# Attention with the scores transposed: keys on the partitions, the running maximum taken over ScalarE's copies of the scores in SBUF

## The chip, the core and the metric

The kernel runs on one core of a Trainium2 chip. The metric is the device time of one execution in microseconds (us); the time of a kernel is the median over its runs.

## What is computed

Four sequences of 1024 tokens of 512 features pass one pre-normalised transformer layer: attention with 8 heads of 64, then a gated feed-forward network whose weights are packed in four bits. Cut to the attention, which alone is changed:

```python
def _L0_attn_ref(x, Wq, bq, Wk, bk, Wv, bv, Wo, bo):     # x: layernorm of the input
    q, k, v = (to_heads(t) for t in (x @ Wq + bq, x @ Wk + bk, x @ Wv + bv))
    scores = jnp.einsum('bdsh,bdth->bdst', q, k) / SCALE  # SCALE = sqrt(8)
    weights = jax.nn.softmax(scores, axis=-1)
    feats = jnp.einsum('bdst,bdth->bdsh', weights, v)
    feats = feats.transpose(0, 2, 1, 3).reshape(B, S, F)
    return feats @ Wo + bo
...
x = x + _L0_attn_ref(_layernorm(x), ...)
x = x + _L0_ffn_ref(_layernorm(x), ...)                   # silu(gate) * up, down, RMS norm
```

All of it is float32 and the softmax subtracts each row's maximum.

## The kernel before

The program has three blocks one after the other: a preparation (the packed weights are decoded and stored), the attention, and the feed-forward network (FFN). The attention takes the four batch rows in turn; a row has 4 pairs of heads. Every engine has its own list of instructions, written out by hand, and the lists meet at semaphores; an engine does its list in order.

A row has 64 units, each one tile of 128 queries of one head against all 1024 keys, the queries on the partitions. `scores` makes a unit's scores in PSUM with four fp32r matmuls (the head's keys are split into a high and a low part, and the queries' high and low parts are stacked on the 128 partitions). VectorE takes the negative maximum of each query straight from PSUM (L753). ScalarE does the exponential from PSUM with that maximum as its bias and sums each row in the same instruction (L591). TensorE transposes the unit's eight 128x128 tiles (L868, two units behind, `LAG`), and ScalarE (L551) and VectorE (L701) copy one half each to SBUF as `probsT`. Every four units the product with the values follows (`pv`, L817, the two heads on the two halves of the output partitions), with two transposes that spread the reciprocal of the sums (L822). In between stand the "fillers" of `attention_schedule`: the projections of queries and keys for the next pair (`qk`), of the values (`v`), and the transposes of the next row's input (`xt`). All of these share two banks of PSUM in turn (`general_psum`, class `Ring`); `emptied` tells that a bank was read. Splitting queries and keys costs VectorE the casts of L648 and GpSimd the subtractions of L476. A row ends with a tail: the output projection per tile (`wo`), residual and statistics on VectorE, the scale on GpSimd (L485, L488), the normalisation on ScalarE (L558), the transpose (`x1t`, L856) and the stores.

Of the kernel before, what the change touches and what calls it, by code (L numbers as in the profile page):

```python
# [7 lines left out]
P = 128  # L8
# [3 lines left out]
KT = F // P  # L12
# [8 lines left out]
UNITS = PAIRS * ST * 2  # L21
PV_UNITS = 4
LAG = 2
# [6 lines left out]
XT_UNITS = (43, 45, 46, 47, 49, 50, 51, 52)  # L30
# [20 lines left out]
def attention_schedule(last):  # L51

    filler = {g: [] for g in range(UNITS)}
    for i in range(EARLY_V, ST):
        filler[i - EARLY_V].append(("v", i))
    for c in range(UNITS // PV_UNITS - 1):
        filler[PV_UNITS * c + PV_UNITS + LAG + 1].append(("pv", c))
    per_pair = UNITS // PAIRS
    for p in range(PAIRS - 1 if last else PAIRS):  # L60

        for n, u in enumerate(((5, 8, 9, 12), (1, 5, 8, 12), (1, 4, 6, 9), (0, 6, 9, 13))[p]):
            filler[per_pair * p + u].append(("qk", (p + 1) % PAIRS, n))
    if not last:
        for i in range(ST):
            filler[XT_UNITS[i]].insert(0, ("xt", i))

    tail = []  # L70
    for i in range(ST + 2):
        if i == 2:
            tail.append(("pv", UNITS // PV_UNITS - 1))
        if i < ST:
            tail.append(("wo", i))
        elif not last:
            tail.append(("v", i - ST))
        if i >= 2:
            tail.append(("x1t", i - 2))
    return filler, tail  # L80
# [189 lines left out]
def build_attention(nc, x, x_first, featsT, Wq, Wk, Wv, bv, Wo, bo, ident, consts_of, bq_scaled, minus_half,  # L270
# [4 lines left out]
    PER_PAIR = UNITS // PAIRS  # L275
    PV_CHUNKS = UNITS // PV_UNITS
    PV_TOKENS = PV_UNITS // 2 * P
# [3 lines left out]
    body, last_row = (Ring([u for g in range(UNITS) for u in filler[g]] + [u for u in tail if u[0] != "x1t"], 2)  # L281
                      for filler, tail in (schedule, last_schedule))
    assert first.total % 2 == 0 and body.total % 2 == 0

    qk_order = {u: n for n, u in enumerate(u for g in range(UNITS) for u in schedule[0][g] if u[0] == "qk")}
    PROBS = 4

    ctx = ExitStack()
    with ctx:
# [4 lines left out]
        probs = late("probs", [P, PROBS, SEQ])  # L294
        probsT = late("probsT", [P, 2, ST, 2, PV_TOKENS])
        late_parts = [late(n, [P, 2, SEQ], f32r) for n in ("q_parts1", "k_high1", "k_low1")]
# [8 lines left out]
        xn = sb("xn", [P, 2, F])  # L305
        xnT = sb("xnT", [P, KT, SEQ])
        qk_full = sb("qk_full", [P, 2, NC])

        q_parts, k_high, k_low = ([sb(name + "0", [P, 2, SEQ], f32r), late_parts[n]]
# [1035 lines left out]
```

## Time and profile before

| what | us |
|---|---|
| median of 3 runs (1919.71 to 1920.84) | 1920.32 |
| the profiled execution, its own time | 1919.4 |
| its span, first to last instruction | 1917.6 |
| TensorE busy over the span | 1762.1 (92%) |
| VectorE busy | 1315.6 (69%) |
| ScalarE busy | 1036.7 (54%) |
| GpSimd busy | 828.2 (43%) |
| preparation, up to the first scores | 79.1 |
| the four rows of the attention | 314.3, 313.8, 310.2, 279.8 |
| from the last transpose of the attention to the end | 620.4 |

The profile is of one execution; its span leaves out 1.8 us around the instructions. Busy time is a union, so instructions of one engine that overlap count once. The last row is shorter since it projects nothing for a next row.

### The profile page before, as it was taken

The page shows a single profiled execution, that of the slowest core. Times are in us where ns is not written, and L with a number is a line of the kernel's source. Part 1 is how long each engine was busy: PE and PEld are TensorE (multiplying, and loading weights), DVE is VectorE, ACT ScalarE, POOL GpSimd, SP SyncE. Part 2 cuts the span into 40 slices and gives each one's busy share as a digit, 9 for nine tenths or more (in the row PEclk, how much of TensorE's full clock was granted, in tenths as well). Part 3 has the DMA queues.
Part 4 walks back from the last instruction along what each step waited for, and adds up shares of the span by engine and source line. Part 5 has one row for each costly group of instructions (what it writes and reads, how often), then busy time and mean ns, then how long its engine had stood idle before and what let it go on. Part 6 is the DMA issues. An engine that isn't in the chain of part 4 may idle for free. (4 is left out here: it accounts for less than half of the span.)

```text
span 1917.6 us, 28251 instructions
## 1 busy us (share of the span) xinstructions
PE 1762.1 (92%) x8902; PEld 1185.5 (62%) x8902; DVE 1315.6 (69%) x2003; ACT 1036.7 (54%) x1811; POOL 828.2 (43%) x647
## 2 busy tenths in 40 slices
PE   2899999999998999999999999996999999999995
PEld 2466666556666646666655666754767667667663
DVE  6356666546666645666554666754998998999996
ACT  2235555324555423555533555634778777777775
POOL 0322322403231321332140322123988988988986
PEclk7999999999999999999999999997999999999998
DMA  8100010420001050000032000048102202202101
GB/s 297 72 17 18 12 28 6 127 67 17 17 12 28 16 173 12 23 12 24 11 104 72 1 1 1 1 127 328 45 17 71 87 16 71 87 11 77 44 11 55
DMA packets 74268, 106.40 MB, mean 55 GB/s; under 512 B 7458, under 2 KB 40746, under 8 KB 73258
## 3 DMA queue, kind: packets, MB, share of 16 engines
q1 hardware_dynamic: 74154, 104.95, 16.6%
q8 instruction: 64, 1.05, 0.2%
q14 instruction: 50, 0.41, 0.1%
HBM read 62.72 MB, written 42.21 MB: 55 GB/s over the span
## 5 line engine op out<-in xcount | busy, mean ns | idle before, releaser
L591 ACT ACTIVATE probs<-score_psum,neg_max 128x1024 f32<-128x1024 f32 x256 | 285.2, 1114 | 352.3 <-DVE neg_max L753 339.8
L1289 PE MATMUL ffn_psum<-x_parts,w 128*128 (+1 forms) x1408 | 360.4, 401 | 35.3 <-DMA x_parts<-x_parts_scratch 14.9
L753 DVE TENSOR_REDUCE neg_max<-score_psum 128x1 f32<-128x1024 f32 x256 | 312.4, 1220 | 34.1 <-PE score_psum L845 33.0
L1289 PEld LDWEIGHTS ffn_psum<-x_parts,w 128*128 128x128 f32 x1408 | 257.7, 189 | 124.3 <-DVE part L1230 25.7
L476 POOL TENSOR_TENSOR q_parts<-qk_full,q_parts 64x512 fp32r<-64x512 f32 x64 | 81.4, 1271 | 552.7 <-DVE q_parts L648 550.2
L1110 POOL TENSOR_TENSOR gate_up_sum<-part 128x512 f32<-128x512 f32 x176 | 269.5, 1533 | 94.0 <-DVE part L1230 93.2
L701 DVE COPY probsT<-transpose_psum 128x512 f32<-128x512 f32 x256 | 175.5, 685 | 182.8 <-PE transpose_psum L868 181.7
L868 PE MATMUL transpose_psum<-ident,probs 128*128 128x128 f32 x2048 | 267.3, 273 | 20.1 <-ACT probsT L551 18.2
L1230 DVE SCALAR_TENSOR_TENSOR part<-ffn_psum,consts,part 128x512 f32<-128x512 f32 x352 | 248.1, 741 | 53.1 <-PE ffn_psum L1289 26.1
L868 PEld LDWEIGHTS transpose_psum<-ident,probs 128*128 128x128 f32 x2048 | 234.6, 140 | 79.4 <-issue 56.4
L476 POOL TENSOR_TENSOR k_low<-qk_full,k_high 64x512 fp32r<-64x512 f32 x128 | 163.2, 1275 | 229.8 <-DVE k_high L648 222.3
L845 PE MATMUL score_psum<-k_high,q_parts 128*128 128x512 f32 x512 | 227.5, 444 | 17.6 <-POOL k_low L476 10.2
L1121 POOL TENSOR_TENSOR yT<-yT,down_part 128x512 f32<-128x512 f32 x160 | 238.4, 1509 | 5.0 <-ACT down_part L1162 5.0
L817 PE MATMUL general_psum<-probsT,v 128*64 128x256 f32 x2048 | 235.1, 382 | 4.7 <-ACT xnT L531 4.7
L1145 ACT ACTIVATE part<-ffn_psum,consts 128x512 f32<-128x512 f32 x352 | 217.5, 702 | 18.0 <-PE ffn_psum L1289 18.0
L551 ACT ACTIVATE probsT<-transpose_psum 128x512 f32<-128x512 f32 x256 | 152.4, 595 | 105.5 <-PE transpose_psum L868 103.8
L845 PE MATMUL score_psum<-k_low,q_parts 128*128 128x512 f32 x512 | 203.1, 397 | 0.0
L817 PEld LDWEIGHTS general_psum<-probsT,v 128*64 128x64 f32 x2048 | 141.5, 137 | 92.4 <-issue 22.4
L1297 PE MATMUL ffn_psum<-h_high,w 128*128 128x512 f32 x352 | 148.8, 423 | 15.9 <-DVE h_low L1203 12.6
L1297 PE MATMUL ffn_psum<-h_low,w 128*128 128x512 f32 x352 | 139.3, 396 | 0.0
L661 DVE TENSOR_TENSOR featsT<-general_psum,recip_cols 128x256 f32<-128x256 f32 x64 | 27.2, 425 | 143.1 <-ACT recip_cols L544 143.1
L807 PE MATMUL general_psum<-wv,xnT 128*128 128x512 f32 x256 | 117.5, 603 | 0.0
(95 smaller groups left out, 2200.8 us busy)
## 6 DMA issues: line engine op xcount, KB each, us to landing
x_parts_scratch<-probs SPq DMA_DIRECT2D x64, 256.0 KB, 2.8
x_parts<-x_parts_scratch SPq DMA_DIRECT2D x7, 2048.0 KB, 7.8
x_in<-in_L_attn_x_dram SPq DMA_DIRECT2D x48, 256.0 KB, 2.6
ffn_values<-stage SPq DMA_DIRECT2D x33, 256.0 KB, 3.4
w<-ffn_values SPq DMA_DIRECT2D x11, 768.0 KB, 15.5
residual<-in_L_attn_x_dram SPq DMA_DIRECT2D x32, 256.0 KB, 2.8
x_scratch<-x_out SPq DMA_DIRECT2D x32, 256.0 KB, 2.1
residual<-x_scratch SPq DMA_DIRECT2D x8, 1024.0 KB, 5.3
```

The costliest lines, as they stand in the source:

```text
L476: nc.gpsimd.tensor_tensor(low[rows, h, tok], qk_full[own, n % 2, :], parts[own, h, tok].bitcast(f32), ALU.subtract).then_inc(low_ready, 1)
L591: nc.scalar.activation(probs[:, g % PROBS, :], score_psum[:, g % 2, :], ACT.Exp, bias=neg_max[:, g % PROBS, :], accum_out=sums[:, g // PV_ ...
L753: nc.vector.tensor_reduce(neg_max[:, g % PROBS, :], score_psum[:, g % 2, :], AX.X, ALU.max, negate=True).then_inc(max_ready, 1)
L817: nc.tensor.matmul(out_bank[h * HD:(h + 1) * HD, 0:PV_TOKENS], v[:, t, p * P + h * HD:p * P + (h + 1) * HD], probsT[:, c % 2, t, h, :], st ...
L845: last = nc.tensor.matmul(score_psum[:, g % 2, n * NC:(n + 1) * NC], q_parts[s][:, h, st * P:(st + 1) * P], k_part[s][:, h, n * NC:(n + 1) ...
L868: last = nc.tensor.transpose(transpose_psum[:, n, k * P:(k + 1) * P], probs[:, g % PROBS, t * P:(t + 1) * P], ident[:])
L1110: nc.gpsimd.tensor_tensor(gate_up_sum[:, s, which, :], part[:, s, 2 * which, :], part[:, s, 2 * which + 1, :], ALU.add).then_inc((gate_sum ...
L1121: nc.gpsimd.tensor_tensor(yT[:, j, :], yT[:, j, :], down_slot(i, j), ALU.add).then_inc(y_added, 1)
L1145: nc.scalar.activation(part[:, s, n // 2, :], psum[:, bank, :], ACT.Copy, scale=group_scale(use)).then_inc(emptied[bank], 1)
L1230: nc.vector.scalar_tensor_tensor(part[:, s, n // 2, :], psum[:, bank, :], group_scale(use), part[:, s, n // 2, :], ALU.mult, ALU.add).then ...
L1289: last = nc.tensor.matmul(psum[:, bank, :], w[:, i, which * KT + k, :], x_part(ph.chunk_of(use), part, k), start=part == 0, stop=part == 1)
L1297: last = nc.tensor.matmul(psum[:, bank, :], w[:, i, 2 * KT + j, :], moving[:, i % SLOTS, :], start=moving is h_high, stop=moving is h_low)
```

## The change

The unit is turned round. A row now has 8 blocks (a pair of heads and one half of the queries, 512), and a block has 8 units, each a tile of 128 keys against those 512 queries for both heads: 128 partitions by 1024 columns, as before, but with the keys on the partitions, so that the exponentials already stand as the product with the values wants them. The splits into high and low parts, the transposes of the probabilities and their two copies, and the maximum from PSUM are gone. In their place, per unit:

- `scores`: one float32 matmul per head over 64 rows, the heads on rows 0 to 63 and 64 to 127.
- `copy_scores` on ScalarE: the scores from PSUM to `probs` in SBUF.
- `running_max` on VectorE: the elementwise maximum of that copy and `run_max`, both in SBUF (7 per block).
- `subtract_max` on VectorE: one block later, the copy plus the spread negative maximum (PSUM), in place.
- `exponentials` on ScalarE, in place, SBUF to SBUF.
- `part_sums` on GpSimd: the sum of the block's eight tiles, 128x1024 each, in SBUF (7 per block).

And per block: `transpose_max` (8 transposes), `negative_max` (VectorE), `spread_max` (8 small matmuls), the product with the values in two halves, and `sum` (two matmuls with ones, whose reciprocal VectorE takes over 512 columns). The units go in pairs through every engine's list. The buffers of the tail become four deep (`XN`).

```diff
-PV_UNITS = 4
-LAG = 2
+HALVES = SEQ // NC
+BLOCKS = PAIRS * HALVES
+UNITS = BLOCKS * ST
...
+QK_UNITS = ((2, 4, 10, 12), (18, 20, 26, 28), (34, 36, 37, 42), (50, 58, 60, 61))
+V_UNITS = (0, 1, 3, 5, 6, 7)
...
+    for c in range(BLOCKS - 2):
+        filler[ST * (c + 2)] += [("pv", c, 1), ("sum", c)]
...
+    for c in range(BLOCKS - 1):
+        filler[ST * (c + 1) + ST - 1].append(("pv", c, 0))
+
+    tail = [("pv", BLOCKS - 2, 1), ("sum", BLOCKS - 2), ("spread", BLOCKS - 1)] + [("wo", i) for i in range(4)]
+    tail += [("pv", BLOCKS - 1, 0), ("pv", BLOCKS - 1, 1), ("sum", BLOCKS - 1), ("x1t", 0), ("x1t", 1)]
...
+                        pool.wait_ge(part_sum_step, before)
+                        nc.gpsimd.tensor_tensor(part_sum[:], part_sum[:], probs[:, c % 2, t], ALU.add
+                                                ).then_inc(part_sum_step, 1)
...
+                c = BLOCKS - 1
+                for i in range(XN):
+                    part_sums(c, b, (1, ) if i == 0 else (2 * i, 2 * i + 1))
+                    scale_of_x1(i, b)
...
+            def copy_scores(g, b):
+                c, t = g // ST, g % ST
+                act.wait_ge(scores_done, b * (2 * UNITS) + 2 * (g + 1))
...
+                nc.scalar.activation(probs[:, c % 2, t], score_psum[:, g % 2], ACT.Copy).then_inc(raw_done, 1)
+
+            def exponentials(c, t, b):
+                act.wait_ge(add_done, b * UNITS + (c * ST + t + 1))
+                nc.scalar.activation(probs[:, c % 2, t], probs[:, c % 2, t], ACT.Exp).then_inc(exp_done, 1)
...
+                for g in range(0, UNITS, 2):
+                    copy_scores(g, b)
+                    copy_scores(g + 1, b)
...
+                    if g >= ST:
+                        for t in (g % ST, g % ST + 1):
+                            exponentials(g // ST - 1, t, b)
...
+            def running_max(g, b):
+                c, t = g // ST, g % ST
+                dve.wait_ge(raw_done, b * UNITS + (2 + g + 1))
...
+                nc.vector.tensor_tensor(run_max[:], probs[:, c % 2, t], before, ALU.max).then_inc(max_done, 1)
...
+                nc.vector.tensor_tensor(probs[:, c % 2, t], probs[:, c % 2, t], max_psum[:], ALU.add
+                                        ).then_inc(add_done, 1)
...
+                    nc.vector.reciprocal(recip[:], general_psum[:, bank, :]).then_inc(emptied[bank], 1)
...
+                for g in range(0, UNITS, 2):
+                    c, t = g // ST, g % ST
+                    if t:
+                        running_max(g, b)
+                    running_max(g + 1, b)
+                    if c:
+                        subtract_max(c - 1, t, b)
+                        subtract_max(c - 1, t + 1, b)
+                    if t == ST - 2:
+                        negative_max(c, b)
...
+                for h in range(2):
+                    rows = slice(h * HD, (h + 1) * HD)
+                    nc.tensor.matmul(score_psum[:, g % 2, h, :], kT[rows, p % 2, t * P:(t + 1) * P],
+                                     qT[rows, p % 2, tok], start=True, stop=True).then_inc(scores_done, 1)
+
+            def transpose_max(c, b):
+                pe.wait_ge(max_done, b * (BLOCKS * MAXES) + (1 + (c + 1) * MAXES))
+                if c:
+                    pe.wait_ge(add_done, b * UNITS + c * ST)
...
+                for g in range(0, UNITS, 2):
+                    c, t = g // ST, g % ST
+                    scores(g, b)
+                    scores(g + 1, b)
+                    if c and t == 0:
+                        spread_max(c - 1, b)
+                    for use in filler[g] + filler[g + 1]:
...
+                        project(use, b)
+                    if t == ST - 2:
+                        transpose_max(c, b)
```

What stands in the lists, at the three places that the prediction speaks of. ScalarE before, in the first pair of heads: a row's exponential from PSUM (L591), then the copy of a half unit of transposed probabilities (L551).

```order
L551 ACTIVATE probsT<-transpose_psum 128x4x128 [waits transposed]
L586 REGISTER_ALU
L590 REGISTER_ALU [waits max_ready]
L591 ACTIVATE probs,sums<-score_psum,neg_max 128x1024 [waits transposed]
L550 REGISTER_ALU
```

ScalarE now, in the second block of a row (L558 is `copy_scores`, L562 `exponentials`, L542 a projection's copy).

```order
L558 ACTIVATE probs<-score_psum 128x1024 [waits part_sum_step,values_done,scores_done]
L561 REGISTER_ALU
L562 ACTIVATE probs<-probs 128x1024 [waits add_done]
L561 REGISTER_ALU
L562 ACTIVATE probs<-probs 128x1024 [waits add_done]
L534 REGISTER_ALU
L542 ACTIVATE kT<-general_psum,consts 128x512 [waits general_done]
L548 REGISTER_ALU
```

The exponentials, which waited for a maximum of their own unit, now wait for the subtractions (`add_done`) and stand between the copies of one pair of units and those of the next.

VectorE before, in the same stretch: a unit's maximum from PSUM (L753) and the copy of its other half (L701).

```order
L752 REGISTER_ALU
L753 TENSOR_REDUCE neg_max<-score_psum 128x1 [waits scores_done]
L700 REGISTER_ALU
L701 COPY probsT<-transpose_psum 128x4x128 [waits transposed]
L707 RECIPROCAL recip<-sums 128x4 [waits exp_done]
```

VectorE now, one pair of units of the second block (L658 is `running_max`, L669 `subtract_max`).

```order
L656 REGISTER_ALU [waits raw_done]
L658 TENSOR_TENSOR run_max<-probs,run_max 128x1024 [waits max_done]
L651 REGISTER_ALU
L656 REGISTER_ALU [waits raw_done]
L658 TENSOR_TENSOR run_max<-probs,run_max 128x1024 [waits max_done]
L669 TENSOR_TENSOR probs<-probs,max_psum 128x1024 x2
```

Both maxima of a pair, which wait for ScalarE's copies (`raw_done`), stand ahead of both subtractions, which read no copy of that pair.

TensorE before, one unit of the first pair of heads: scores (L845), a filler, and the transposes of an earlier unit (L868).

```order
L842 REGISTER_ALU
L845 MATMUL score_psum<-k_high,q_parts 128x512
L845 MATMUL score_psum<-k_low,q_parts 128x512
L845 MATMUL score_psum<-k_high,q_parts 128x512
L845 MATMUL score_psum<-k_low,q_parts 128x512
L807 MATMUL general_psum<-wv,xnT 128x512 x4
L868 MATMUL transpose_psum<-ident,probs 128x128 x8
```

TensorE now, at the border of the second and third block (L830 is `pv`, L877 `transpose_max`, L866 `scores`, L886 `spread_max`, L839 `sum`).

```order
L830 MATMUL general_psum<-probs,v 64x512 x8
L870 REGISTER_ALU
L877 MATMUL max_psum<-ident,run_max 128x128 x8
L863 REGISTER_ALU
L866 MATMUL score_psum<-qT,kT 128x512 x2
L863 REGISTER_ALU
L866 MATMUL score_psum<-qT,kT 128x512 x2
L882 REGISTER_ALU
L886 MATMUL max_psum<-ident,neg_max 128x128 x8
L830 MATMUL general_psum<-probs,v 64x512 x8
L839 MATMUL general_psum<-part_sum,ones 64x512 x2
```

The next block's first scores and the spread maximum stand behind the transposes of the maximum, which wait for the last subtraction of the block before.

## Rows read from the trace of the kernel before

**Rows 1.** Stretches: four rows of attention, then the rest. Columns: stretch, length, busy (instructions) of each engine.

```profile
core 0: us, PE busy (x) PEld busy (x) DVE busy (x) ACT busy (x) POOL busy (x), PEclk, DMA share, GB/s
79.10:393.40 314.30, 300.97 (x1632) 194.77 (x1633) 187.76 (x306) 142.66 (x248) 79.08 (x74) 0.99 0.13 37
393.40:707.20 313.80, 300.76 (x1632) 194.61 (x1632) 187.79 (x306) 142.67 (x248) 79.09 (x74) 0.99 0.14 41
...
1017.40:1297.20 279.80, 274.41 (x1555) 181.62 (x1553) 168.23 (x267) 137.15 (x236) 61.89 (x60) 1.00 0.10 29
1297.20:1917.60 620.40, 546.13 (x2240) 396.29 (x2240) 544.04 (x746) 453.22 (x802) 510.88 (x344) 0.97 0.19 70
```

**Rows 2.** Groups by line, second row: busy us, mean ns, idle before and releaser.

```profile
L753 DVE TENSOR_REDUCE neg_max<-score_psum 128x1 f32<-128x1024 f32 x64 | 78.1, 1221 | 8.5 <-PE score_psum L845 8.2
L591 ACT ACTIVATE probs<-score_psum,neg_max 128x1024 f32<-128x1024 f32 x64 | 71.3, 1114 | 94.1 <-DVE neg_max L753 90.1 <-PE transpose_psum L868 4.0
L701 DVE COPY probsT<-transpose_psum 128x512 f32<-128x512 f32 x64 | 43.9, 686 | 48.9 <-PE transpose_psum L868 48.6
L551 ACT ACTIVATE probsT<-transpose_psum 128x512 f32<-128x512 f32 x64 | 38.1, 595 | 25.3 <-PE transpose_psum L868 24.9
L516 POOL TENSOR_TENSOR residual<-residual,bo_rows 128x512 f32<-128x512 f32 x8 | 10.1, 1269 | 9.1 <-DMA residual<-in_L_attn_x_dram 8.9 <-POOL k_low L476 0.2
L558 ACT ACTIVATE xn<-x_out,x_shift,x_rstd 128x512 f32<-128x512 f32 x8 | 6.9, 862 | 19.3 <-POOL x_shift L488 19.3
L655 DVE TENSOR_TENSOR v<-general_psum,bv_rows 128x512 f32<-128x512 f32 x8 | 5.5, 692 | 16.5 <-PE general_psum L807 16.5
L485 POOL TENSOR_TENSOR x_rstd<-x_var_eps,minus_half 128x1 f32<-128x1 f32 x8 | 4.4, 551 | 11.7 <-DVE x_minus_mean L694 11.6
L707 DVE RECIPROCAL recip<-sums 128x4 f32<-128x4 f32 x16 | 2.7, 169 | 0.1
L488 POOL TENSOR_TENSOR x_shift<-x_minus_mean,x_rstd 128x1 f32<-128x1 f32 x8 | 1.5, 189 | 0.6
L692 DVE TENSOR_SCALAR x_var_eps<-x_mean_var 128x1 f32<-128x1 f32 x8 | 1.2, 154 | 0.3
```

**Rows 3.** The group of the FFN's silu, ScalarE from SBUF to SBUF.

```profile
L1153 ACT ACTIVATE silu<-gate_up_sum 128x512 f32<-128x512 f32 x88 | 55.7, 633 | 45.7 <-POOL gate_up_sum L1110 45.7
```

**Rows 4.** TensorE in order of time, first row: start, us, engine, line, what.

```profile
301.08 0.48 PE L845 MATMUL score_psum<-k_high,q_parts 128*128 128x512 f32 x1
...
301.87 0.39 PE L845 MATMUL score_psum<-k_low,q_parts 128*128 128x512 f32 x1
305.55 3.59 PE L801 MATMUL general_psum<-xnT,wq 128*128 128x512 f32 x8
308.98 1.04 PE L868 MATMUL transpose_psum<-ident,probs 128*128 128x128 f32 x8
310.87 3.67 PE L817 MATMUL general_psum<-probsT,v 128*64 128x256 f32 x32
```

**Rows 5.** In order of time, first row: from TensorE to VectorE to ScalarE.

```profile
310.98 1.23 DVE L753 TENSOR_REDUCE neg_max<-score_psum 128x1 f32<-128x1024 f32 x1 [0.23 <-PE score_psum L845]
312.31 1.11 ACT L591 ACTIVATE probs<-score_psum,neg_max 128x1024 f32<-128x1024 f32 x1 [1.88 <-DVE neg_max L753]
```

**Rows 6.** GpSimd and VectorE in order of time, in the FFN.

```profile
1420.37 1.30 POOL L1121 TENSOR_TENSOR yT<-yT,down_part 128x512 f32<-128x512 f32 x1
1420.51 1.71 DVE L1203 TENSOR_TENSOR h_low<-h,h_high 128x512 fp32r<-128x512 f32 x1
1421.62 1.74 POOL L1121 TENSOR_TENSOR yT<-yT,down_part 128x512 f32<-128x512 f32 x1
1423.46 0.68 DVE L1198 TENSOR_TENSOR h<-silu,gate_up_sum 128x512 f32<-128x512 f32 x1
```

**Rows 7.** Stretches of TensorE alone: length, busy, granted clock.

```profile
75.10:79.10 4.00, 0.01 (x1) 1.00 0.00 0
79.30:82.70 3.40, 3.40 (x7) 0.50 0.02 5
82.70:110.00 27.30, 27.30 (x92) 1.00 0.04 10
```

More of the change, by code:

```diff
@@ L444, in program @@
                         load_x(m, b)
+                parts = 0
                 for i in range(ST):
@@ L603, in program @@
+                for use in tail:
+                    if use[0] == "wo":
+                        i = use[1]
+                        if i < XN:
+                            for t in (2 * i, 2 * i + 1):
+                                exponentials(BLOCKS - 1, t, b)
+                        normalise_x1(i, b)
                     if use[0] == "x1t":
                         high_x1(use[1], b)
-                    if n and tail[n - 1][0] == "wo":
-                        normalise_x1(tail[n - 1][1], b)
@@ L782, in project @@
                 ring = ring_of(b)
-                bank = ring.bank[use]
+                kind = use[0]
+                bank = ring.bank["pv", use[1], 0] if kind == "pv" else ring.bank[use]
                 out_bank = general_psum[:, bank, :]
-                if b is not None:
+                if kind == "pv" and use[2]:
+                    pass
+                elif b is not None:
                     pe.wait_ge(emptied[bank], b * body.turns[0] + (first.turns[0] + ring.turn[use]))
@@ L825, in project @@
+                    last.then_inc(values_done, 1)
+                    return
+                elif kind == "sum":
+                    c = use[1]
+                    pe.wait_ge(part_sum_step, b * (BLOCKS * MAXES) + (1 + (c + 1) * MAXES))
+                    for h in range(2):
+                        last = nc.tensor.matmul(out_bank[h * HD:(h + 1) * HD, :], ones[:], part_sum[:, h, :],
+                                                start=True, stop=True)
                 elif kind == "wo":
@@ L849, in scores @@
-                last.then_inc(scores_done, 1)
+                c, t = g // ST, g % ST
+                p, tok = place(c)
+                if g == 0:
+                    for k in range(2):
+                        pe.wait_ge(emptied[k], b * body.turns[k] + first.turns[k])
+                elif t == 0 and c % HALVES == 0:
+                    keys = ("qk", p, 3)
+                    pe.wait_ge(emptied[ring_of(b).bank[keys]], empty(keys, b))
+                pe.wait_ge(raw_done, b * UNITS + (2 + g - 2 + 1))
@@ new lines, in spread_max @@
+            def spread_max(c, b):
+                pe.wait_ge(neg_max_ready, b * BLOCKS + (c + 1))
+                for h in range(2):
+                    for j in range(CT):
+                        n = h * CT + j
+                        last = nc.tensor.matmul(max_psum[:, h, j * P:(j + 1) * P],
+                                                neg_max[:, n:n + 1].to_broadcast([P, P]), ident[:], start=True,
+                                                stop=True)
+                last.then_inc(max_spread, 1)
```

477 lines of the change are left out of this document (208 added, 269 removed).

## The prediction

> **What bounds the kernel now.** I read the stretches of the four rows first [rows 1]: in a row of 313.8 us TensorE is busy 300.8 us, VectorE 187.8, ScalarE 142.7, GpSimd 79.1. TensorE waits for almost nothing, and the others wait for it or for one another: in the groups by line [rows 2] ScalarE's exponential (L591) idles 94.1 us a row, mostly for VectorE's maximum. So a row takes as long as TensorE's list. The order of time [rows 4] prices that list. A float32 product of 512 columns with 4 contraction tiles is 8 records in 3.59 us, 0.43 us apart. A unit's four fp32r score products start 0.26 us apart on average (0.79 us from first to last start). Eight transposes take 1.04 us. The 32 records of a product with the values (256 columns each, the two heads on two column halves) take 3.67 us, 0.115 us each, where 256 columns one after the other would take 0.215: the halves run side by side.
>
> **TensorE's list after the change.** Scores: 64 units, each two float32 products, four records. One after the other that is 4 x 0.43 = 1.72 us a unit, 110 us a row; with the two heads side by side on the two row halves 0.86 and 55. The rows show side by side for column halves only [rows 4]; I take it for row halves too, as the nearest row, and keep 1.72 as a rival. On this the Trainium skill, TensorEngine Tiling (Array Packing), Key Properties, says that tiles of 64 rows are independent and run matmuls in parallel; no row here shows it, and by it a unit costs 0.86 us, by the records in sequence 1.72. The rest: product with the values 8 x 6.9 = 55 (twice the columns of the 3.44 us that 32 records need), transposes of the maximum 8 x 1.04 = 8, its spread 8 x 2 x 1.04 = 17 (float32, two records each), sums 7, projections 32 x 3.44 = 110, the input's and output's transposes 10. Together 262 us against 300.8 busy now. If TensorE still set the time, the change would gain. It does not, by what follows.
>
> **What the new operations cost.** VectorE: 1024 against 512 columns is 1.221 against 0.686 (L753, L701), 0.535 more [rows 2]. A product of one SBUF and one PSUM operand over 512 takes 0.692 (L655), so a subtraction takes 1.23. Two SBUF operands over 512 take 0.68 undisturbed (L1198) [rows 6], so a running maximum takes 1.21. ScalarE: 1024 columns from PSUM take 1.114 (L591 against L551's 0.595 for 512) [rows 2], a copy 1.11; silu from SBUF takes 0.633 for 512 [rows 3], 0.04 more than L551, so an exponential in SBUF takes 1.15. GpSimd: 1.269 for 512 columns (L516), 0.189 for one (L488) [rows 2], so an addition over 1024 takes 2.35 if 0.19 is fixed, 2.54 if nothing is; I take 2.35. A hand-over between engines costs 0.1 (L753 ends at 312.21, L591 starts at 312.31) [rows 5], from TensorE 0.23.
>
> The reciprocal now covers 512 columns. L707 takes 0.169 us for 4 columns, L692 0.154 for 1 [rows 2]. If a column costs what any read costs, 512 take 0.69, as L655; if all 15 ns over L692 fall on three more columns, it is 5 ns a column and 2.7. I take 2.1, nearer to the upper end, as L707 is the row of this operation and is the slower one. 
>
> **The lock.** The rows of the FFN show the two engines excluding each other [rows 6]: GpSimd's L1121 runs from 1420.37 to 1421.67; VectorE's L1203, two SBUF operands, starts at 1420.51 and takes 1.71 instead of 0.68, ending 0.55 after GpSimd's; the next L1121 takes 1.74 instead of 1.30 since L1203 is in front of it. Now 7 running maxima and 7 GpSimd additions a block stand in this relation. Subtractions read PSUM with one SBUF operand and are free of it.
>
> **The chain of a pair.** Within a block the lists close a ring. ScalarE copies units g and g+1; VectorE takes two maxima and then subtracts twice; ScalarE does two exponentials; and only behind these stand the next copies, which the next maxima wait for. Without the lock: copy 1.11 + 0.1 + maxima 2.42 + subtractions 2.46 + 0.1 + second exponential 1.15 = 7.3 us a pair. With it, from the end of a first exponential: 0.1 + addition 2.35 + maximum (1.08 left behind the lock) + addition 2.35 + maximum 1.08 + subtraction 1.23 + 0.1 + exponential 1.15 = 9.4, and 9.5 with the small gaps between holders; whether the first maximum or the second addition goes first changes nothing. I take 9.5. What else stands in a pair (a projection's copy on ScalarE, statistics on VectorE) fits under GpSimd's additions. TensorE's share of a pair, 1.72 us of scores and up to 6.9 of fillers, is hidden.
>
> **A block.** From the last subtraction to the next block's first exponential: hand-over 0.15, transposes 1.04, first scores 0.86 + 0.23, two copies 2.2, the maximum behind the last addition (ends 4.9), subtraction, exponential: 8.5 at full clock. But in a block's last pair TensorE has 1.72 + 3.44 us of work in 9.5 and idles about 4. After 4.0 us of idling the granted clock was 0.50 (the 1.2 GHz level) for 3.4 us, then 1.00 [rows 7]; transposes and the first scores at half speed make it 10.8; I take 10.2. Then three pairs: the first has one addition fewer, but the reciprocal (2.1, then 0.69, behind the sum, 1.5 us after the first exponential) fills the same time: 9.5 each. Block: 10.2 + 28.5 = 38.7. A row: block 0, which subtracts nothing and is TensorE's own work, 8 x 0.86 + 8 projections x 3.44 = 34.4; block 1 (clock up, no reciprocal, one addition fewer) 8.3 + 8.4 + 19 = 35.7; six blocks x 38.7 = 232.2.
>
> **The tail.** From block 6's last subtraction: transposes 1.9 at half clock, values and sum 4.4, reciprocal and product 2.9, hand-overs: the first of the last block's subtractions starts at 10.1, its exponentials end at 13.8, the addition at 16.2, scale (0.55 + 0.19: L485, L488) and normalisation (0.86: L558) [rows 2] at 18. Three more rounds follow, because ScalarE's normalisation stands between exponentials and waits for GpSimd's scale behind two additions: 1.15 + 0.1 + 4.7 + 0.74 + 0.1 + 0.86 = 7.65 each. The last addition ends at 39.3, sum 41, reciprocal and product 44, then four output projections, two of values and six transposes, 6 x 3.44 + 6 x 0.44 = 23.3, and a hand-over: 68.
>
> **The sum.** Row: 34.4 + 35.7 + 232.2 + 68 = 370.3, against 313.8. Four rows 1481; add 7 us in each of the first three (GpSimd's powers and the normalisation, a two-port copy that waits for its additions), take 5 off the last. The first scores start at 76 instead of 79.1 (no split to wait for: the last weights' product ends at 75.1 [rows 7], its copy takes 0.69). Span: 76 + 1497 + 620.4 for the unchanged rest [rows 1] = 2193; 1.8 around it, and 0.9 from the profiled execution (1919.4) to the median (1920.3): **2195**. A measurement of this kernel tells about 0.2% from no change.
>
> Own range: reciprocal 0.69 or 2.7 (-33, +19), clock always up (-41), addition 2.54 (+32): 2120 to 2250.
>
> **Rivals.** The first: additions slip into the subtractions' time, because VectorE gets both maxima before GpSimd's second addition. A pair is 7.3 except where the reciprocal stands: block 34.3, block 1 30.2, a row 32 less: 2055. Against it: in [rows 6] whoever waits goes next, and the second maximum asks only when the first is done, later than GpSimd.
>
> The second: the scores run one after the other. Block 0 costs 6.9 more, a border 1.2, and in a block's first pair TensorE (scores 3.44, spread 1.9, values 3.44, sum 0.9) is late by 2: 29 a row, 2310. For it: no row shows row halves.
>
> The third, on the other side: TensorE stays the bound and the kernel gets faster. The engines' sums speak for it: 262 us for TensorE; for VectorE 56 x 1.21 + 64 x 1.23 = 147 and some 40 of what stays; for ScalarE 64 x 2.26 = 145 and some 25; for GpSimd 56 x 2.35 = 132 and some 18. If the pairs overlap as these sums allow, a row is 262 + the 13 that TensorE idles now = 275, the last 34 less: 1765. It decides where a pair is under 6.1 us: to end at 1297.2 as now, 1297.2 - 76 - 16 - 4 x (34.4 + 68) leaves 28.4 for each of 28 blocks, 18.2 of it for three pairs. The chain without any lock is 7.3, so this needs more overlap than the lists' order gives.
>
> **How the numbers follow.** Forecast 0.62, slipping additions 0.12, sequential scores 0.14, TensorE's bound 0.09, within 0.2% 0.02, the rest slower. The range reaches from below the slipping additions to above the sequential scores: 2000 to 2340. Faster 0.10, same 0.02, slower 0.88.
>
> **What the profile would show.** A TensorE busy far below 300 us a row with gaps of several us at L877 and L866; L658 well above 1.21 us in the mean, near 2; L480 near 2.4 to 3.5; ScalarE's L562 waiting for L669 and its L558 waiting for nothing. Score records of one unit starting in pairs would confirm the row halves; 0.43 apart throughout would not. It is wrong if L658 stays at 1.2 (no lock), if pairs come under 7 us, or if the reciprocal is at an end of its bounds.

## The result, and the profile after

| | us |
|---|---|
| before, median | 1920.32 |
| after, median of 3 runs (2248.89 to 2251.19) | 2249.57 |
| ratio | 1.172, 95% interval 1.170 to 1.174 |
| predicted | 2195, range 2000 to 2340 |

The kernel is slower by 329 us. The stretches of the profiled execution after answer to [rows 1]: the second and the fourth row of the attention, then the rest; the last two lines cut out of the first row its last six blocks and its tail. Columns: stretch, length, busy time (instructions) of each engine, granted clock of TensorE.

```profile
464.30:853.50 389.20, 300.52 (x1056) 127.78 (x1056) 251.43 (x226) 152.63 (x168) 151.26 (x82) 0.89 0.11 33
1241.20:1629.10 387.90, 279.72 (x976) 117.99 (x976) 235.67 (x198) 146.62 (x156) 151.09 (x80) 0.86 0.07 21
1629.10:2248.90 619.80, 546.25 (x2240) 396.55 (x2240) 543.99 (x746) 453.03 (x802) 510.67 (x344) 0.97 0.19 71
...
146.17:382.21 236.04, 178.30 (x681) 76.28 (x681) 172.74 (x128) 107.41 (x117) 106.38 (x48) 0.88 0.04 13
382.21:464.30 82.09, 64.77 (x192) 27.98 (x192) 37.91 (x62) 19.76 (x24) 31.82 (x29) 0.85 0.27 80
```

A row grows from 313.8 to 389.2 us, the rest does not change (620.4 to 619.8). TensorE is busy 300.5 us, which is no longer 96% of the row but 77%, and part of it at the lower clock. VectorE rises from 187.8 to 251.4 and GpSimd from 79.1 to 151.3, and neither is busy for the whole row: no engine is the bound. What bounds is the order in which they wait. The groups of the second row, which answer to [rows 2], name it (busy, mean ns of one, idle before and what ended it):

```profile
L480 POOL TENSOR_TENSOR part_sum<-part_sum,probs 128x1024 f32<-128x1024 f32 x48 | 114.8, 2393 | 113.0 <-ACT probs L562 111.1
L658 DVE TENSOR_TENSOR run_max<-probs,run_max 128x1024 f32<-128x1024 f32 x48 | 88.2, 1837 | 40.0 <-ACT probs L558 39.1
L669 DVE TENSOR_TENSOR probs<-probs,max_psum 128x1024 f32<-128x1024 f32 x64 | 75.0, 1213 | 0.0
L562 ACT ACTIVATE probs<-probs 128x1024 f32<-128x1024 f32 x64 | 67.3, 1055 | 126.2 <-DVE probs L669 124.1
L558 ACT ACTIVATE probs<-score_psum 128x1024 f32<-128x1024 f32 x64 | 62.1, 1020 | 53.2 <-PE score_psum L866 53.2
L877 PE MATMUL max_psum<-ident,run_max 128*128 128x128 f32 x64 | 13.8, 387 | 44.4 <-DVE probs L669 44.4
L683 DVE RECIPROCAL recip<-general_psum 128x512 f32<-128x512 f32 x8 | 26.9, 3358 | 25.0 <-PE general_psum L839 24.9
```

ScalarE's exponential waits 124 us a row for VectorE's subtraction, GpSimd's addition 111 us for the exponential, TensorE's transposes of the maximum 44 us for VectorE: a ring, that is, a circle of waits through the engines' lists. A subtraction of 1024 columns takes 1.21 us, a running maximum of as many 1.84. One pair of units in order of time:

```profile
635.28 2.19 ACT L562 ACTIVATE probs<-probs 128x1024 f32<-128x1024 f32 x2 [4.58 <-DVE probs L669]
636.50 4.78 POOL L480 TENSOR_TENSOR part_sum<-part_sum,probs 128x1024 f32<-128x1024 f32 x2 [4.72 <-ACT probs L562]
637.95 1.93 ACT L558 ACTIVATE probs<-score_psum 128x1024 f32<-128x1024 f32 x2
639.08 4.54 DVE L658 TENSOR_TENSOR run_max<-probs,run_max 128x1024 f32<-128x1024 f32 x2 [2.70 <-ACT probs L558]
643.54 2.34 DVE L669 TENSOR_TENSOR probs<-probs,max_psum 128x1024 f32<-128x1024 f32 x2
644.78 2.19 ACT L562 ACTIVATE probs<-probs 128x1024 f32<-128x1024 f32 x2 [4.91 <-DVE probs L669]
```

From exponential to exponential it is 9.50 us. The 4.78 us of GpSimd are two additions. The second begins at 638.93, the first maximum starts at 639.08 and takes 3.28 us in place of 1.22, ending 1.1 us after the addition does (641.27); the second maximum then takes 1.22. Together they take 4.54 us for what takes 2.4. This is the lock of the prediction. The copies stand behind the exponentials, the maxima behind the copies, the subtractions behind the maxima, and the next exponentials behind these.

### The profile page after: what moved, and what is told of

Same layout as the page of the kernel before. It is cut to its first block and busy times, and to the rows that moved or that the text cites. A ratio compares the mean times of both kernels' runs of the same rounds, so it can differ in the third digit from the quotient of the medians.

```text
span 2248.9 us, 23135 instructions
## 1 busy us (share of the span) xinstructions
PE 1763.2 (78%) x6598; PEld 921.3 (41%) x6598; DVE 1565.3 (70%) x1683; ACT 1075.8 (48%) x1491; POOL 1118.5 (50%) x680
## 5 line engine op out<-in xcount | busy, mean ns | idle before, releaser
L480 POOL TENSOR_TENSOR part_sum<-part_sum,probs 128x1024 f32<-128x1024 f32 x192 | 461.2, 2402 | 451.0 <-ACT probs L562 441.9
L562 ACT ACTIVATE probs<-probs 128x1024 f32<-128x1024 f32 x256 | 269.1, 1056 | 510.8 <-DVE probs L669 502.2
L658 DVE TENSOR_TENSOR run_max<-probs,run_max 128x1024 f32<-128x1024 f32 x192 | 352.9, 1838 | 163.9 <-ACT probs L558 159.0
L558 ACT ACTIVATE probs<-score_psum 128x1024 f32<-128x1024 f32 x256 | 248.6, 1020 | 222.8 <-PE score_psum L866 220.1
L866 PE MATMUL score_psum<-qT,kT 64*128 64x512 f32 x1024 | 290.0, 690 | 34.6 <-ACT probs L558 24.9
L669 DVE TENSOR_TENSOR probs<-probs,max_psum 128x1024 f32<-128x1024 f32 x256 | 300.0, 1213 | 0.0
L830 PE MATMUL general_psum<-probs,v 128*64 128x512 f32 x1024 | 259.2, 652 | 47.7 <-ACT xnT L537 21.6
L877 PE MATMUL max_psum<-ident,run_max 128*128 128x128 f32 x256 | 55.9, 392 | 197.2 <-DVE probs L669 197.2
L683 DVE RECIPROCAL recip<-general_psum 128x512 f32<-128x512 f32 x32 | 107.4, 3357 | 104.7 <-PE general_psum L839 104.5
L866 PEld LDWEIGHTS score_psum<-qT,kT 64*128 64x128 f32 x1024 | 98.9, 211 | 187.4 <-issue 140.7
L830 PEld LDWEIGHTS general_psum<-probs,v 128*64 128x64 f32 x1024 | 73.1, 148 | 205.1 <-issue 140.5
L848 PE MATMUL general_psum<-wo,featsT 128*128 128x512 f32 x256 | 127.0, 652 | 19.1 <-DVE featsT L686 19.1
L816 PE MATMUL general_psum<-xnT,wq 128*128 128x512 f32 x256 | 119.3, 610 | 25.9 <-DVE featsT L686 25.2
```

The costliest lines, as they stand in the source:

```text
L480: nc.gpsimd.tensor_tensor(part_sum[:], part_sum[:], probs[:, c % 2, t], ALU.add).then_inc(part_sum_step, 1)
L558: nc.scalar.activation(probs[:, c % 2, t], score_psum[:, g % 2], ACT.Copy).then_inc(raw_done, 1)
L562: nc.scalar.activation(probs[:, c % 2, t], probs[:, c % 2, t], ACT.Exp).then_inc(exp_done, 1)
L658: nc.vector.tensor_tensor(run_max[:], probs[:, c % 2, t], before, ALU.max).then_inc(max_done, 1)
L669: nc.vector.tensor_tensor(probs[:, c % 2, t], probs[:, c % 2, t], max_psum[:], ALU.add).then_inc(add_done, 1)
L830: last = nc.tensor.matmul(out_bank[h * HD:(h + 1) * HD, :], v[:, t, p * P + h * HD:p * P + (h + 1) * HD], probs[:, c % 2, t, h, :], start= ...
```

## Experiments

Each kernel is the changed one with the edit shown. The ratio is to the kernel before, with its interval. Lines of code that are added shift the numbers, so the same instruction has another line in some fences; the names tell it.

### The lock and the ring of a pair

**small_adds.** GpSimd adds only 32 of each head's 512 columns; the other sums are left out.

```diff
-nc.gpsimd.tensor_tensor(part_sum[:], part_sum[:], probs[:, c % 2, t], ALU.add
+nc.gpsimd.tensor_tensor(part_sum[:, :, 0:32], part_sum[:, :, 0:32], probs[:, c % 2, t, :, 0:32], ALU.add
```

> GpSimd adds only 32 of each head's 512 columns, so the sums are left incomplete; everything else and every wait stays. An addition falls from 2.35 to about 0.3 us, and VectorE's two-operand maximum no longer meets a long one. Theory (ring of lists plus the lock): a pair of units falls from 9.5 to about 7.1 us (copy 1.02, maxima 2.5, subtractions 2.35, exponential 1.1, hand-overs 0.2), the maximum's mean from 1.84 to about 1.25; a block falls from 39 to 33.5, a tail by about 9 us: 2055 us. Rival (the ring alone sets the pair, the lock is hidden): a pair stays at 9.5, only the tail gets shorter: about 2210 us.

2083.1 us, ratio 1.085 (1.083 to 1.086), 28 us above the theory and far from the rival. 166 of the 329 us hang on the length of these additions. The maxima fall to 1.224 us in the mean, 1.227 at most; the seven blocks behind the first one of the first row take 29.7 to 37.9 us (35.2 to 41.0 in the changed kernel), its tail 69.7 in place of 82.1.

```profile
L659 DVE TENSOR_TENSOR run_max<-probs,run_max 128x1024 f32<-128x1024 f32 x42 | 51.4, 1224 | 38.2 <-ACT probs L559 37.5
```

**max_psum_after.** The additions stay, but the maximum reads the scores in PSUM, behind ScalarE's copy, so that only one operand is in SBUF; the next scores of that bank wait for it.

```diff
-nc.vector.tensor_tensor(run_max[:], probs[:, c % 2, t], before, ALU.max)
+nc.vector.tensor_tensor(run_max[:], score_psum[:, g % 2], before, ALU.max)
...
+pe.wait_ge(max_done, b * (BLOCKS * MAXES) + (1 + maxes(g - 2)))
```

> The running maximum reads the scores in PSUM instead of ScalarE's copy, but still after that copy: one SBUF operand instead of two, the order of the lists unchanged, GpSimd's additions at full length. Theory (the lock comes from the second SBUF operand): the maximum takes 1.23 us beside a running addition, a pair falls to about 7.2, a block to about 34: 2100 us. Rival (GpSimd slows VectorE whatever it reads, or the ring is longer than 7.3 by itself): a pair stays above 9 and the time within 30 us of 2249.

2124.0 us, ratio 1.106 (1.104 to 1.108). One pair:

```profile
594.92 2.19 ACT L562 ACTIVATE probs<-probs 128x1024 f32<-128x1024 f32 x2 [2.85 <-DVE probs L669]
596.14 4.80 POOL L480 TENSOR_TENSOR part_sum<-part_sum,probs 128x1024 f32<-128x1024 f32 x2 [3.14 <-ACT probs L562]
597.76 1.99 PE L868 MATMUL score_psum<-qT,kT 64*128 64x512 f32 x8
600.19 2.48 DVE L658 TENSOR_TENSOR run_max<-score_psum,run_max 128x1024 f32<-128x1024 f32 x2 [4.17 <-ACT probs L558]
603.83 2.19 ACT L562 ACTIVATE probs<-probs 128x1024 f32<-128x1024 f32 x2 [2.85 <-DVE probs L669]
```

The two maxima take 2.48 us beside GpSimd's two additions, which run undisturbed as well (2.40 each). So the second operand in SBUF is what made them exclude each other, and it is worth 126 us. The pair shown still takes 8.9 us, since TensorE has two projections in it and its scores come at 597.76: with the lock gone TensorE is late in such a pair. The 41 us between this run and small_adds stand mostly in the tail, 78.9 against 69.7 in the first row, some 37 us in four rows, where the length of GpSimd's additions still counts.

**copies_first.** The lock stays, the ring is cut: the exponentials of a pair stand behind the next pair's copies.

```diff
-if g >= ST:
-    for t in (g % ST, g % ST + 1):
-        exponentials(g // ST - 1, t, b)
+if g >= ST + 2:
+    for t in ((g - 2) % ST, (g - 2) % ST + 1):
+        exponentials((g - 2) // ST - 1, t, b)
```

> The two operands in SBUF stay, and with them the lock; only the ring of a pair is cut: ScalarE copies the scores of the next pair before it takes the exponentials of this one, so a copy no longer stands behind the subtractions that stand behind the maxima. Theory (two causes, lock and ring, each with its own price): the pair falls from 9.5 us to what VectorE needs by itself, two maxima at 1.84 and two subtractions at 1.21, 6.1 us, and where TensorE has a projection in it to about 8; seven blocks a row become 4 to 8 us shorter each, 28 to 56 us a row, so 2030 to 2140, at 2110 the likeliest. Rival (the lock alone sets the pace; VectorE and GpSimd share the port whatever ScalarE's order is): no change, 2240 to 2255.

2190.3 us, ratio 1.141 (1.139 to 1.142): 59 us, less than half of the 140 that I expected. The maxima still take 1.73 in the mean. Of the 59 us, 32 come from block 1 of each row (27.2 us in place of 35.2); the six blocks behind it fall only from 233.6 to 227.1 in the second row. Inside a block pairs of exponentials now start 4.2 to 10.6 us apart. But the last pair of a block stands behind the next block's first copies; these come behind TensorE's transposes, and those behind the last subtractions, so that the step to it is 12.2 to 14.4 us in four of the six blocks of the second row:

```profile
214.32 2.34 DVE L671 TENSOR_TENSOR probs<-probs,max_psum 128x1024 f32<-128x1024 f32 x2
216.80 1.94 PE L879 MATMUL max_psum<-ident,run_max 128*128 128x128 f32 x8 [6.51 <-DVE probs L671]
```

TensorE's transposes wait 6.5 us there for the last subtractions (27 us a row, 44 in the changed kernel). This cut of the ring is neither nothing nor the whole.

**max_psum_first.** Lock and ring both: the maximum reads PSUM ahead of the copy, and the copy waits for it.

```diff
-dve.wait_ge(raw_done, b * UNITS + (2 + g + 1))
+dve.wait_ge(scores_done, b * (2 * UNITS) + 2 * (g + 1))
...
+act.wait_ge(max_done, b * (BLOCKS * MAXES) + (1 + maxes(g)))
...
-nc.vector.tensor_tensor(run_max[:], probs[:, c % 2, t], before, ALU.max)
+nc.vector.tensor_tensor(run_max[:], score_psum[:, g % 2], before, ALU.max)
```

> The running maximum reads the scores in PSUM ahead of ScalarE's copy, and the copy waits for it, since the two may not read one bank at a time. No second SBUF operand, and the maxima of the next pair no longer wait for the copies behind the exponentials. Theory (ring and lock both gone): a pair is set by VectorE's own 4.9 us, a block falls to 28 to 30 us, near TensorE's own work: about 1980 us (1950 to 2030). Rival (the lock was all of it): the same as with the maximum after the copy, about 2100 us.

2004.9 us, ratio 1.045 (1.043 to 1.046): 245 us of the 329, and 60 more than the two separate prices (126 and 59) add up to. I read this as lock and ring each hiding part of the other. It is not shown apart from another reading: copies_first cuts the ring in another place, and pays for it where a block ends, so its 59 may be less than what the ring costs. In the first row the blocks take 23.1 to 35.1 us where they took 35.2 to 41.0.

### The tail of a row

**tail_order.** In the changed kernel the last output tiles came 5.9 us apart. I first took ScalarE's list for the cause: the high part of a tile stands behind the normalisation of two tiles on.

```diff
-normalise_x1(i, b)
-if use[0] == "x1t":
-    high_x1(use[1], b)
+    normalise_x1(i, b)
+if use[0] == "x1t":
+    i = use[1]
+    high_x1(i, b)
+    if 2 <= i and i + 2 < ST:
+        normalise_x1(i + 2, b)
```

> Only ScalarE's list in the tail: the copy of a transposed output tile stands ahead of the normalisation of the tile two behind it, as in the kernel before, instead of behind it. Theory (in the tail VectorE's split, residual addition and statistics, GpSimd's scale, ScalarE's normalisation and copy form a ring of 5.9 us a tile): a tile falls to TensorE's 3.9 us, five tiles a row, 10 us a row: about 2211 us. Rival (the stores of the parts set that pace): no change, 2249 us within 5.

2250.4 us, ratio 1.172 (1.170 to 1.174): no change, and the tiles still 5.87 to 5.94 apart. That theory fell. The order of time of the changed kernel shows what came last:

```profile
441.43 0.60 ACT L582 ACTIVATE probs<-max_psum 128x512 fp32r<-128x512 f32 x1 [0.84 <-DMA x_parts_scratch<-probs]
442.06 0.69 DVE L703 TENSOR_TENSOR probs<-max_psum,probs 128x512 fp32r<-128x512 f32 x1 [3.26 <-ACT probs L582]
442.66 0.68 DVE L697 TENSOR_TENSOR x_out<-general_psum,residual 128x512 f32<-128x512 f32 x1
443.90 0.99 SPq L427 DMA_DIRECT2D x_parts_scratch<-probs  x2
447.31 0.60 ACT L582 ACTIVATE probs<-max_psum 128x512 fp32r<-128x512 f32 x1 [0.80 <-DMA x_parts_scratch<-probs]
```

A high part waits for the store of the tile two before, and SyncE issues that store only behind the store of `x_out` of a later tile, which VectorE makes behind the split. The release that ended last was a DMA's, with an engine's list behind it.

**early_parts.** SyncE stores the parts of a tile as soon as they are split.

```diff
 use = ("wo", i)
+if i == XN:
+    store_parts(b, 0)
+    store_parts(b, 1)
+    parts = 2
 sp.wait_ge(emptied[ring_of(b).bank[use]], empty(use, b))
```

> Only SyncE's list is changed: the parts of an output tile are stored as soon as they are split, two tiles behind the tile whose sum empties a bank, and not four tiles behind it. Theory (the 14 us that the tail of a row took over my 68 are this list: the store of a tile's parts stands behind the store of a residual sum that comes after the next split, and the high part two tiles on waits for its landing): the tiles come every 4 us in place of 5.9, the tail falls from 82 to 71, four rows give 43 us, 2207, between 2195 and 2215. Rival (the 5.9 us are the ring of sum, statistics, GpSimd's power, normalisation and split): within 5 us of 2249.6.

2230.5 us, ratio 1.162 (1.160 to 1.164): 19 us, less than half of the 43 expected, with the tiles 4.9 to 5.0 apart. Now the other list ends the wait:

```profile
442.79 0.85 ACT L573 ACTIVATE xn<-x_out,x_shift,x_rstd 128x512 f32<-128x512 f32 x1 [3.64 <-POOL x_shift L499]
443.54 0.57 ACT L586 ACTIVATE probs<-max_psum 128x512 fp32r<-128x512 f32 x1
```

**both_orders.** The last two edits together.

> The changed kernel with both lists of the tail changed at once: SyncE stores a tile's parts as soon as they are split, and ScalarE takes the high part of a tile ahead of the normalisation of two tiles on. One alone left the tiles 5.9 us apart (ScalarE's list) or 4.95 (SyncE's). Theory (two rings in a row, the second hidden by the first): the tiles come every 3.9 us, TensorE's own time for one, as in the run first_parts; from the second split on 8 to 10 us a row less, 32 to 40 in all: 2205 to 2220. Rival (what the tail gives back, the half clock at the head of the next row takes): 2225 to 2235, as early_parts.

2209.5 us, ratio 1.151 (1.150 to 1.153): 40 us, 10 a row. In the first row the tail falls from 82.1 to 74.6, and block 0 of the rows behind it from 37.4 to 38.4 down to 35.8. The high parts come 3.87 apart and wait for TensorE alone:

```profile
439.22 0.60 ACT L586 ACTIVATE probs<-max_psum 128x512 fp32r<-128x512 f32 x1 [0.42 <-PE max_psum L905]
443.09 0.60 ACT L586 ACTIVATE probs<-max_psum 128x512 fp32r<-128x512 f32 x1 [0.51 <-PE max_psum L905]
```

So tail_order had removed a ring of 5 us that lay hidden under one of 5.9.

### What remains to the kernel before

**first_parts.** max_psum_first, early_parts and tail_order together.

> The maximum from PSUM ahead of the copy, the early store of the parts, and ScalarE's high part ahead of the normalisation of two tiles on, together. If the causes add: 2004.9 less the 43 of the stores, 1962, between 1945 and 1975. If the rows were held elsewhere (TensorE's half clock after the tail): above 1985.

1969.3 us, ratio 1.026 (1.025 to 1.028): 36 below max_psum_first, so the prices of blocks and tail add nearly.

**tail_sums.** As first_parts, and TensorE takes the sums of a row's last block, inside the second half of its values.

```diff
-part_sums(c, b, (1, ) if i == 0 else (2 * i, 2 * i + 1))
...
+nc.tensor.matmul(general_psum[h * HD:(h + 1) * HD, total, :], ones[:],
+                 probs[:, c % 2, t, h, :], start=t == 0, stop=t == ST - 1)
```

> As the run first_parts, and the sums of the last block of a row are taken by TensorE, ones times its probabilities inside the second half of its values, so that GpSimd adds nothing in the tail. Theory (the rounds of 7.6 us in the tail are paced by GpSimd's two additions of 2.4 and by what they hold up): a round falls to 4.5 to 5.5 us, the last sum comes earlier, 9 to 12 us a row, 36 to 48 in all below first_parts, 1915 to 1930, about the time of the kernel before. Rival (the rounds are TensorE's output tiles at half clock, 5.4 us each): 8 us a row at most, and the sixteen added multiplications of ones take 3.6 of it: 1940 to 1960.

1953.9 us, ratio 1.018 (1.016 to 1.020). The later rounds of exponentials fall from 7.6 and 7.5 to 4.2 us, a little below the theory's 4.5 to 5.5, but the gain is 15 and not 36 to 48: in first_parts and here alike the first round takes 8.1 and TensorE does the four output tiles (15.67 us) ahead of the last values; and the sums are its work now.

**copied_out.** As tail_sums, and ScalarE copies values and sums of six blocks out of PSUM, so that TensorE need not wait for the reciprocal.

```diff
+nc.scalar.activation(out, general_psum[:, bank, :], ACT.Copy).then_inc(emptied[bank], 1)
...
+nc.vector.reciprocal(recip[:], sums_copy[:]).then_inc(recip_done, 1)
```

> As the run tail_sums, and for six of the eight blocks of a row ScalarE copies the values and their sums out of the two general banks at once; VectorE's reciprocal and product read the copies in SBUF, one pair later. Theory (the reciprocal's 3.36 us count by what they hold: TensorE's next projection waits 2.3 us for the bank and then runs 5.4 us at half clock in place of 3.7, and the next maximum comes behind the product): 3.5 us less in each of 24 blocks, 84 us, 1870, between 1850 and 1925, below the kernel before at about 1919. Rival (VectorE's own time is the bound there: the reciprocal is as long as before, and its product now reads two operands in SBUF beside GpSimd's additions): 1940 to 1960.

1960.6 us, ratio 1.022 (1.020 to 1.023): 7 slower than tail_sums, and at the end of the rival's range. TensorE's projection follows at once, and the wait stands one pair on. The product with both operands in SBUF takes 0.69 to 2.49 us, where it took 0.69 from PSUM:

```profile
243.73 3.34 DVE L735 RECIPROCAL recip<-sums_copy 128x512 f32<-128x512 f32 x1
247.71 2.48 DVE L681 TENSOR_TENSOR run_max<-score_psum,run_max 128x1024 f32<-128x1024 f32 x2
249.04 1.02 ACT L575 ACTIVATE probs<-score_psum 128x1024 f32<-128x1024 f32 x1 [6.54 <-DVE run_max L681]
250.12 3.78 PE L916 MATMUL score_psum<-qT,kT 64*128 64x512 f32 x8 [6.75 <-ACT probs L575]
```

**divide_late** puts reciprocal and product ahead of the negated maximum of the block; **divide_halves** makes them in two halves.

```diff
-if c >= 2 and t == 2:
-    divide(c - 2, b)
 if t == ST - 2:
+    if c >= 2:
+        divide(c - 2, b)
     negative_max(c, b)
```

> As the run copied_out, but the reciprocal and its product stand in VectorE's list ahead of the negated maximum, in the last pair of a block, where VectorE waited 1 to 6 us for TensorE's transposes, and not in the second pair, where the next two maxima, and behind them the copies and the next scores, waited for them (6.75 us of TensorE). Theory (the cost is not in the 3.36 us but in what stands behind them): 2.5 to 4 us less in each of 24 blocks, 60 to 95 us below 1960, so 1865 to 1900, less than the kernel before. Rival (VectorE is as late there: the negated maximum, the spread and the next subtractions come 3 us later in each block): 1940 to 1965.

> As divide_late, but the reciprocal is made in two halves of 256 columns, one in the third pair and one in the last. Theory: each half costs a pair 2.0 us of VectorE, which a pair with a projection or a half of the values (5.6 us of TensorE against 4.9 of VectorE) can nearly hide: as divide_late or some 10 us less, 1855 to 1900. Rival (two delays in place of one): 1905 to 1950.

divide_late takes 1949.1 us, ratio 1.015 (1.013 to 1.016), inside its rival's range, and divide_halves 1951.5, ratio 1.017 (1.015 to 1.018), just above its rival's. In divide_late the negated maximum starts 2.8 to 4.2 us behind the transposes that it reads in five of the six blocks that have a division, where it is 0.04 in copied_out, and the spread waits for it:

```profile
291.10 3.35 DVE L736 RECIPROCAL recip<-sums_copy 128x512 f32<-128x512 f32 x1
291.33 1.06 PE L928 MATMUL max_psum<-ident,run_max 128*128 128x128 f32 x8 [0.57 <-DVE probs L692]
295.22 1.21 DVE L685 TENSOR_REDUCE neg_max<-max_psum 128x8 f32<-128x1024 f32 x1
```

No version beats the kernel before. Where the rest of divide_late is (29 us by the medians, 34 between the two profiled spans) shows in its last rows:

```profile
709.10:1022.80 313.70, 285.87 (x1084) 124.06 (x1084) 225.01 (x226) 162.91 (x181) 134.87 (x75) 0.97 0.13 41
1022.80:1329.90 307.10, 267.39 (x1004) 115.51 (x1004) 213.98 (x198) 157.91 (x168) 132.38 (x73) 0.94 0.08 26
```

Its first three rows take 315.7, 317.9 and 313.7 us, 9 more in all than those of [rows 1]; the last takes 307.1 against 279.8. There a row projects nothing for a next one. The kernel before gives back 34 us for it (313.8 against 279.8), divide_late some 9: as I read it, the first is bounded by TensorE and the second by the chain of copy, maximum and subtraction.

## Why the prediction was right, and where it was not

The sign and the main mechanism, the lock inside a ring of waits, held; the time came out 55 us above the forecast, inside the range and at the upper end of the narrower one (2120 to 2250). The price of the tail was wrong, and part of that miss was made up for by a term that did not show, which is luck. Step by step:

- **The lock.** Predicted: maxima near 2 us. They took 1.84 in the second row. small_adds and max_psum_after show the cause: the second operand in SBUF, beside a long addition. The Trainium skill, SBUF — State Buffer, Who interferes with whom, states that a VectorE instruction with two inputs in SBUF contends with a GpSimd instruction that reads SBUF, and that such contention is an exclusive lock. The rows agree: 1.22 against 1.84 us, up to 3.38.
- **The pair.** 9.5 predicted, 9.50 and 9.53 measured, though with both maxima behind the second addition, where I had them alternate. That the order changes nothing was not quite so: in two pairs of the second row they did alternate (maxima of 1.43 and 3.26 us), and these took 9.1. The rival in which additions slip away, with pairs of 7.3, did not occur. Its sum was off as well: 32 a row less make 2067 and not 2055. Without the lock max_psum_after gave 2124; its six blocks took 208.4 to 211.4 a row, 8.9 us in a pair with two projections, where that rival's 34.3 a block makes 205.8, and its tail 78.9 where the rival kept 68.
- **The blocks.** Six blocks took 236.0 in the first row, and 233.6 in the second, against 232.2. In the first row the border (from a block's last subtraction to the end of the next one's first exponential) took 9.9 on average in place of 10.2 (9.0 to 10.5), with the transposes at half clock (1.94 us) at five of the six, as predicted; the first pair took 10.5 in place of 9.5, as the reciprocal was longer. That the block came out right is in part these two against each other. Block 0 took 35.8 and later 38.4 against 34.4; both_orders, which changes the tail alone, brings the 38.4 to 35.8.
- **The row halves.** The records of the scores start in pairs 6 ns apart, a pair every 0.43 us, and two units take 1.99 us (L866). The second rival is out. The Trainium skill, TensorEngine Tiling (Array Packing), Key Properties, has different tiles run matmuls in parallel; these records agree, and so does the estimate of 0.86 us a unit, four pairs of records for two units.
- **The reciprocal.** Mis-sized: 2.1 predicted, at most 2.7, and 3.36 measured, which is beyond the bounds and one of the signs that I had named of being wrong. My upper bound took all that [rows 2] show from 1 to 4 columns as the price of columns, and was still too low: a slope read off 15 ns does not carry to 512 columns.
- **The tail.** This is the step that failed: 68 predicted, 82.1 measured. Rows of the first tail in order of time, with 382.1 as its zero:

```profile
390.38 3.36 DVE L683 RECIPROCAL recip<-general_psum 128x512 f32<-128x512 f32 x1 [4.98 <-PE general_psum L839]
394.38 2.34 DVE L669 TENSOR_TENSOR probs<-probs,max_psum 128x1024 f32<-128x1024 f32 x2
...
402.02 0.56 POOL L492 TENSOR_TENSOR x_rstd<-x_var_eps,minus_half 128x1 f32<-128x1 f32 x1 [1.70 <-DVE x_minus_mean L722]
402.89 0.86 ACT L569 ACTIVATE xn<-x_out,x_shift,x_rstd 128x512 f32<-128x512 f32 x1 [5.07 <-POOL x_shift L495]
...
426.91 3.36 DVE L683 RECIPROCAL recip<-general_psum 128x512 f32<-128x512 f32 x1 [12.36 <-PE general_psum L839]
...
431.22 5.37 PE L848 MATMUL general_psum<-wo,featsT 128*128 128x512 f32 x8 [2.48 <-DVE featsT L686]
```

  The first subtraction came 2.2 late. From there to the end of the last addition 1.1 more was lost, at the first normalisation: its scale (L492) waited for the statistics of the first output tile, and it ended 9.4 us behind the first subtraction in place of 7.9. The three rounds from it to the last normalisation took 7.6, 7.5 and 7.5, where 7.65 each was predicted. Sum, reciprocal and product were late by 1.6 more. The other 9.2 lie behind them: 33.2 in place of "23.3, and a hand-over". I had priced TensorE's six tiles there and no list; the stores of the parts held them at 5.9 us a tile, and ScalarE's list would have held them at 5. both_orders gives 10 us a row back by changing these lists alone, 7.5 of it in the first tail itself.
- **The additions of 7 us a row** for GpSimd's powers and the normalisation did not show: the first three rows took 389.2, 389.2 and 387.7, the last, which has none of that, 387.9. This offset half of the tail's miss.
- **The signs in the profile.** Two of them failed, though not on the path that set the time. TensorE was busy 300.5 us a row and not far below 300: its list, 262 by my sum, grew in nearly every term (scores 72.5 against 55, products with the values 65.7 against 55, projections 120 against 110, transposes of the maximum 13.8 against 8), at a mean granted clock of 0.89. And ScalarE's copies (L558) waited 53.2 us a row for TensorE's scores, in block 0 and behind the borders, where I had them wait for nothing.

The sum of these per row is 389.2 against 377.3, four rows make 57 us, and first scores (75.15 against 76) and the rest (619.8 against 620.4) take 1.5 off. The third rival, TensorE as the bound, needs 28.4 a block; max_psum_first came to 23.1 to 35.1, and stayed slower.

## What to carry to other kernels

Sum up the engines' work, but then follow one turn of the ring through every list and count which wait stands behind which: here no engine was busy for more than 78% of a row. In this kernel a 128x1024 operation on VectorE beside GpSimd's additions cost what it cost alone while one operand came from PSUM (1.22 us, and 2.36 for the addition); with both operands in SBUF they took turns (1.84, up to 3.38). Price the stores and their list as well as the engines: a ring through SyncE of 5.9 us hid one of 5 through ScalarE, and each had to go before TensorE's 3.9 showed.

## What the runs showed of the hardware

- A reciprocal of 512 columns takes 3.36 us, from PSUM or from SBUF (3.35), 4.9 times a product of as many (0.69).
- An exponential of 1024 columns in SBUF takes 1.06 us and a copy out of PSUM 1.02, less than the 1.15 and 1.11 of my estimates.
- In the attention the granted clock went between 1.00 and 0.50 (2.4 and 1.2 GHz) all along, a mean of 0.88 a row where [rows 1] have 0.99. One such stretch with its neighbours (TensorE alone: length, busy, granted clock); in it TensorE waited 9.0 us for VectorE's last subtraction, and the transposes of the maximum behind that wait took 1.94 us in place of 1.04.

```profile
605.00:612.90 7.90, 2.75 (x14) 1.00 0.00 0
612.91:619.74 6.83, 3.00 (x12) 0.50 0.00 0
619.80:626.00 6.20, 6.20 (x38) 1.00 0.16 42
```
